# Another order of all steps, and another choice of units with prefilled masks, in a four-layer cross-attention kernel

### What is the reference?

```python
for b in range(16):                                # x[b], ctx[b]: 256 x 256
    # layer 0
    x = ln(x + attend(x, x, x, mask_self))         # "self"
    x = ln(x + attend(x, ctx, ctx, mask_cross))    # "cross"
    x = ln(x + relu(x @ W1.T + b1) @ W2.T + b2)
    # layer 1
    qn = ln(x); cn = ln(ctx)                       # "l1"
    x = qn + attend(qn, cn, cn) @ wo + bo
    # layer 2, window of 64 to either side, one key/value head
    a = attend(x, ctx, ctx, window) @ Wo + bo      # "l2"
    gate = silu(concat(a, x) @ Wg + bg)
    out = a * gate + x * (1 - gate)
    x = rms(out); x = x - mean_over_tokens(x)
    # layer 3
    x = x + attend(ln(x), ln(ctx), ln(ctx)) @ wo + bo     # "l3"
    x = x + gelu(ln(x) @ w1 + b1) @ w2 + b2
```

### What was edited?

The change touches three tables and no function. `PRIMED` primes other units: 36 of self instead of 40, 66 of cross instead of 56, 59 max units of l2 instead of 52 and 11 exp units of l2 instead of 13, in all 172 instead of 161. `PRIMES` is the list of the exp units that may be primed at its end, now units 0 to 3 of l2 where it was 0, 2, 3 and 5. `ORDER` is another string of the same 4373 characters. The steps of each lane keep their order among themselves; how the lanes are interleaved is new nearly everywhere. From the last batch's `l2.exp0` on, with which PE is alone with that batch, the steps on PE stand as before, and only which of its l2 units are primed differs.

```diff
 PRIMED = {
     ("self", "max"): (
-        "00010000 00010010 00001110 01100111 00000001 00000111 00010111 00001111 "
-        "01111111 00000001 00000000 00000000 00000000 00010111 01001011 00000100"),
+        "00000010 00001101 00001111 00000001 00000100 00000111 00000111 00010111 "
+        "01110110 00000001 00000001 00000000 00000000 00010111 01011100 00000010"),
     ("cross", "max"): (
-        "11100000 10011111 00000000 11011110 01000100 10000000 11011111 00110001 "
...
+        "10110100 11111110 00000000 01011110 11110000 11000000 10111111 10010001 "
...
     ("l2", "exp"): (
-        "00000000 10000000 00000000 00000000 00000000 10010000 00000000 00000000 "
-        "10100000 00000000 10100000 00000000 10010000 00000000 10100000 00100100"),
+        "00000000 00000000 00000000 10000000 00000000 11100000 00000000 00000000 "
+        "11110000 00000000 00000000 10000000 10000000 00000000 00000000 10000000"),
...
-    "l2.pre7 l2.pre6 l2.prx0 l2.prx2 l2.prx3 l2.prx5 "
+    "l2.pre7 l2.pre6 l2.prx0 l2.prx2 l2.prx1 l2.prx3 "
...
 ORDER = (
-    "AQ0sA0ss0S0A0Q0AA000QA0BA00001ABsAs0B0A00QA0Q0sAA00R0B101Q0110Q1110BsA11000s00BsRBA01R11R0R1A0RA1001"
...
+    "ss0QQsAAA0000Q00A000AQAAAA0QA2000ssAQ1B0SBRA00000QRRA10SB0B01s0110A0B1s01Bs0R01BARA0000101A111001sA0"
```

92 lines of the change are left out of this document (46 added, 46 removed).

### What did one profiled run look like?

How to read it: one execution, slowest core, us unless ns; L and a number is a source line. 1 busy time by engine, 2 the same in 40 slices (tenths; PEclk the granted TensorE clock), 3 DMA queues, 4 the chain that set the end, 5 groups by cost and what they waited for, 6 DMA issues and landing times.

```text
span 2370.6 us, 50134 instructions
## 1 busy us (share of the span) xinstructions
PE 2256.6 (95%) x18291; PEld 1715.8 (72%) x18291; DVE 1599.6 (67%) x3311; ACT 1297.4 (55%) x2723; POOL 517.9 (22%) x1120
## 2 busy tenths in 40 slices
PE   6999999999998999999999999999999999999966
PEld 4777777777776776877767677877778677777744
DVE  6767687775767677576675767676856767586432
ACT  3554556665464656656464656456465654654522
POOL 4221112231112232121212312111232211122100
PEclk9999999999999999999999999999999999999987
DMA  7322213321212133222122332122231321122100
GB/s 224 114 74 60 60 51 86 105 72 35 77 42 69 33 97 82 63 56 71 40 55 71 100 81 58 48 56 72 67 87 51 83 64 42 51 61 53 48 12 12
DMA packets 164242, 159.17 MB, mean 67 GB/s; under 512 B 17824, under 2 KB 162720, under 8 KB 162976
## 3 DMA queue, kind: packets, MB, share of 16 engines
q1 hardware_dynamic: 164000, 155.97, 24.0%
HBM read 35.71 MB, written 4.19 MB: 17 GB/s over the span
## 4 chain that ended last, share of the span: by engine, by line
PE 68%; issue 18%; DVE 5%; POOL 4%; POOLq 3%; ACT 2%; DVEq 1%; DMA 1%; SPq 0%; ACTq 0%
PE bank L1265 16%; PE bank L1255 12%; PE bank L1294 8%; PE bank L1347 7%; PE bank L1326 6%; PE bank L1290 3%; PE bank L1318 3%; PE bank L1246 3%; PE bank L1466 2%; DVE neg_max L1144 2%; PE bank L1321 1%; PE bank L1314 1%; POOL resid L781 1%; POOL rstd L771 1%; PE bank L1496 1%
## 5 line engine op out<-in xcount | busy, mean ns | idle before, releaser
L1144 DVE TENSOR_REDUCE neg_max<-bank 128x2 f32<-128x512 f32 (+1 forms) x1280 | 762.5, 655 | 217.6 <-PE bank L1294 210.7
L927 ACT ACTIVATE probs<-bank 128x512 f32<-128x512 f32 (+1 forms) x1280 | 645.9, 585 | 325.2 <-PE bank L1326 273.4
L1265 PE MATMUL bank<-par,hidden_t 128*128 128x256 f32 x1792 | 418.9, 384 | 6.3 <-ACT hidden_t L862 3.4
L1265 PEld LDWEIGHTS bank<-par,hidden_t 128*128 128x128 f32 x1792 | 334.1, 191 | 58.8 <-ACT hidden_t L862 9.3
L1326 PE MATMUL bank<-query_stack,key_stack 99*128 99x256 bf16 x2048 | 344.4, 274 | 7.2 <-DMA query_stack<-max_rows 4.0
L1294 PE MATMUL bank<-key_stack,query_stack 96*128 96x256 bf16 x2048 | 326.8, 276 | 16.2 <-issue 13.7
L1255 PE MATMUL bank<-tok_t,par 128*128 128x256 f32 x1408 | 334.6, 387 | 4.4 <-ACT tok_t L862 4.4
L1255 PEld LDWEIGHTS bank<-tok_t,par 128*128 128x128 f32 x1408 | 262.2, 193 | 42.6 <-ACT tok_t L862 7.1
L1294 PEld LDWEIGHTS bank<-key_stack,query_stack 96*128 96x128 bf16 x2048 | 195.9, 99 | 111.1 <-issue 33.4
L1347 PE MATMUL bank<-probs,values 128*17 128x256 f32 x4096 | 256.9, 382 | 1.8 <-DVE neg_max L1144 0.9
L1326 PEld LDWEIGHTS bank<-query_stack,key_stack 99*128 99x128 bf16 x2048 | 194.1, 98 | 62.1 <-issue 12.7
(11 more groups left out here) (167 smaller groups left out, 3271.9 us busy)
## 6 DMA issues: line engine op xcount, KB each, us to landing
query_stack<-query_pieces SPq DMA_DIRECT2D x480, 128.0 KB, 2.4
key_stack<-key_pieces SPq DMA_DIRECT2D x384, 128.0 KB, 2.4
c_in<-in_ctx SPq DMA_DIRECT2D x16, 256.0 KB, 3.3
tok_t<-in_x_features SPq DMA_DIRECT2D x16, 256.0 KB, 2.8
m_in<-in_mask_self SPq DMA_DIRECT2D x16, 256.0 KB, 3.1
x_in<-in_x SPq DMA_DIRECT2D x16, 256.0 KB, 3.1
ctx_t<-in_ctx_features SPq DMA_DIRECT2D x16, 256.0 KB, 3.1
m_in<-in_mask_cross SPq DMA_DIRECT2D x16, 256.0 KB, 3.4
```

The source lines that it names most:

```text
L927: a_.activation(probs[:, n % PROB_BUFS, k, :, 0:width(l)], bank[:, :, 0:width(l)], ACT.Exp, scale=SCALE[l]).then_inc(exped, 1)
L1144: v.tensor_reduce(neg_max[:, n % HALVES, t, 2 * (u % 4):2 * (u % 4) + 2], bank[:, :, 0:width(l)], AX.X, ALU.max, negate=True).then_inc(max ...
L1265: last = pe.matmul(bank[:, t, :], src[:, t * P:(t + 1) * P], weight, start=(t == 0 and n == 0), stop=(n == len(parts) - 1), skip_group_che ...
```

### How fast was the old version?

| | |
|---|---|
| median of 3 executions | 2375.08 us (2370.65 to 2376.75) |
| the profiled execution's own time | 2372.76 us |
| its span, first to last instruction | 2370.6 us |
| PE busy | 2256.6 us (95%) |
| PEld busy | 1715.8 us (72%) |
| DVE busy | 1599.6 us (67%) |
| ACT busy | 1297.4 us (55%) |
| POOL busy | 517.9 us (22%) |
| mean granted clock of PE | 0.984 of 2.4 GHz |

### What was expected?

PE was taken as the bound, busy 2256.6 of 2370.6 us. Terms 4.1 - 1.4 + 4.4 + 2.8 + 3.4 + 0.9 = 14.2 us off 2375.08 gave 2360.9 us; own range 2353 to 2367, overall range 2347 to 2376.

### Did it help?

New time over old: 0.9934, so faster.

The changed kernel takes 2358.78 us in the median of 4 runs (2357.82 to 2359.67) beside 2375.41 us for the kernel before (4 runs, 2370.65 to 2376.75): ratio 0.9934, 95% interval [0.9916, 0.9951]. So it is faster, by 16.6 and 21.1 us between the medians; 14.2 were forecast.

A forecast was written before the change was run, and what follows sets the result against it.

The forecast's parts named there:

- rival 1: The middle's other waits or low-clock stretches improve too: 24 us gained in all, 2351 us; chance 0.16.
- the two long waits: PE's waits in the middle: 3.28 us for batch 7's query copies, 3.47 us for batch 4's norm.
- Masks, 4.1 us off PE, 1.4 back: More primed units save PE mask matmuls, 4.1 us; one PE wait behind an ACT copy takes back 1.4.
- The start, 4.4 us: Batch 0: first scores 2.5 us earlier, plus 1.9 us of l2 keys moved into idle time.
- the features were to be 1.6 us late: Start: 416 KB more ahead of batch 0's features, so they come at about 8.0 instead of 6.36 us.
- Batch 7, 2.8 us and 3.4 of clock: At 925 us: added PE work covers 2.8 of a 3.28 us wait; the following low-clock stretch goes, 3.4 us.
- I take all of it as gained: Low-clock stretch after batch 7's wait: its whole 3.4 us counted as gain, with 0 as other bound.
- Batch 4, 0.9 us: At 753 us: two more exp units cut the 3.47 us norm wait to 2.6; the 1.7 us clock loss stays.
- The other waits of the middle, taken as 0: Some 50 us of mostly short PE waits, 60 to 2251 us: no net change, bounds 10 us either way.
- The end: From the last batch's l2.exp0 on, PE's steps stand as before: the end can't change, beyond 0.3 us of masks.
- Rival 2: The waits only move, a new stall appears and the start stays: 5 us gained, 2370 us; chance 0.25.
- Rival 3: Primed banks make ACT's copies and then PE wait, 6.7 us a place: slower, 2388 us with four; chance 0.13.

The follow-up runs named there:

- The second measurement: The unaltered changed kernel measured once more beside the kernel before: 2355.92 us (6 runs) against 2376.97 (11 runs), ratio 0.9913.
- e7_unprimed: e4_par6 with none of cross's 66 max units primed, 132 mask matmuls more on PE: 2372.81 us, ratio 1.0012 to the kernel before.
- e4_par6: Changed kernel with parameter group 6's load moved behind batch 1's six self query copies: 2352.25 us, ratio 0.9903 to the kernel before.
- e3_batch7: Kernel before with only the steps around batch 7's first cross scores reordered: 2372.87 us beside 2373.37, ratio 0.9992.
- e5_columns: e4_par6 with the 56 one-column matmuls of columns_l3 split into three places: 2352.59 us, ratio 0.9917 to the kernel before.
- e6_cover: e5_columns with row_l3 later and two exp units and a weigh step ahead of batch 0's cross.max0: 2349.95 us, ratio 0.9912 to before.
- r2_to960: Changed kernel with steps 335 to 1867 (about 160 to 960 us) in old order and priming: 2358.53 us, ratio 0.9945 to before.

### Why was the prediction right, and where it wasn't?

The direction, and the time within 2.1 us (2360.9 against 2358.78), were right. The second measurement, 5.0 us below the forecast and 21 below its own runs of before, puts the truth between the forecast and rival 1. That the sum came so near is partly luck: by the table above the start and the stretch of the two long waits gave some 6 us less than the sum had for them, masks included (7.3 where it had 13.2), and 3.2 of that came back between the ninth and the fifteenth `cross.q`, for which the sum had no such reason. Point by point:

- **Masks, 4.1 us off PE, 1.4 back.** The busy time of PE fell by 4.0 us, but that includes 2.1 us more in the first 60 us (43.50 against 41.42), where the keys, and the matmuls behind the wait at 48.85 us, run at the lower clock. `e7_unprimed` puts a unit of cross at 0.28 to 0.39 us where the sum had 0.42, which makes 2.8 to 3.8 of the 4.1, and can't rule out the whole. The wait on a primed copy that was taken as 1.4 us is one of 0.5 us in the changed kernel. Net right, within what was measured.
- **The start, 4.4 us: mis-sized.** The first scores came 2.15 us sooner (2.5 said), and the keys' 1.9 us went into the wait. One step on the way was wrong though it didn't show: the features were to be 1.6 us late behind 416 KB more, at about 8.0 us, but ACT's cast of them starts at 6.03 us (before: 6.36). What failed was the step "The start together: 4.4 us", which looked no further than batch 0: by 68 us, 1.0 is left, the wait at 48.85 us having taken 3.63 and its low clock 1.7. `e4_par6` shows the cause, a load put ahead of the copies of the next batch, and gives 4.3 us back at the first `cross.q`.
- **Batch 7, 2.8 us and 3.4 of clock: too much.** At its place both came (no wait, 1.00). Netted they did not: `e3_batch7` alone is worth 0.5 us, with 6.2 outside what its runs allow, and the third to the eighth `cross.q` are 3.8 us closer together where the sum had 7.1 with batch 4. Of the waits 1.7 us are left, so other waits of that stretch grew by some 2.5 us, and of the 3.4 us of clock at most the 2.1 us by which PE's busy time fell. "I take all of it as gained" counted the one stretch of low clock and not that such stretches come and go elsewhere (at 776 us, with the same instructions there). How much of the clock's term is lost can't be told.
- **Batch 4, 0.9 us.** 2.62 us of wait where 2.6 was said. The stretch behind it, said to stay at 1.7, costs 8 x 0.43 = 3.4 in the first trace and 1.7 in the second.
- **The other waits of the middle, taken as 0.** Here the sum was short, by little. Idle time from 60 us on is 49.8 us (53 said, 57.1 before to the same step, though 52.1 to 55.7 in the other traces of the old order). Between the ninth and the fifteenth `cross.q`, where the sum had 3.5 us of masks alone, the traces have 6.7: 2.3 of waits and 4.4 of busy time. Bounds of 10 us held. Which of the small waits shrank, and by which exchange of steps, no run here shows.
- **The end.** Taken as unchanged. From `l2.exp0` on it takes 102.7 us and took 104.6, but from 100.8 to 104.6 in the four traces with the old steps: no change is shown.
- **The rivals.** Rival 2 (the waits only move) holds in part: for the start, with the stall of 48.85 us, and for some 2.5 us of batch 7's stretch; the rest outweighed it. Rival 3 has nothing: no wait on a primed copy above 0.5 us. Rival 1 is partly true.

The Trainium skill (TensorE: Matmul & The Clock Gate, HAM oscillation) ties the lower clock to idle gaps of PE. The stretches behind the waits at 48, 752 and, before, 925 us agree. `e4_par6` doesn't: it has the clock at 0.57 with PE busy 12.00 of 12 us, and in `e5_columns` and `e6_cover`, without the run of 56 one-column matmuls, it stays at 1.00 there. So gaps aren't all that the clock goes by in this kernel.

The fastest kernels here are `e4_par6`, `e6_cover` and `e5_columns`, 0.9903, 0.9912 and 0.9917 of the kernel before. All three have the load of parameter group 6 behind the copies.

### What carries over to other kernels?

When a wait goes, follow the queue past it to the next two or three transfers that somebody waits for: a large load that is moved to fill a gap stands ahead of someone's copies. A gain at one place is worth its netted value at a later mark, so compare the same instruction of both kernels every few hundred us before calling it gained. Executions of one kernel differ by more than one such place is worth; where many variants share a stretch, the time between two marks in all their traces tells more than the medians of a few runs.

### What did the hardware show that was not expected?

- The granted clock falls though PE never waits: in eleven traces from 1.00 to 0.50 while 56 matmuls of 128x1 run back to back (7.3 to 8.7 us). In the two traces with 24 of them there it stays at 1.00.
- With a load of 1408 KB issued behind them, six copies of 128 KB land 2.3 to 3.0 us after their issue; with it ahead of them 6.7 to 7.1 us, and PE waits 3.63 us. The DMA engines are full either way (1.00 and 1.05).
- A wait of 2.80 us near 1202 us is in one trace and missing in that of a kernel with the same steps there (`r2_to960`). The end from the last batch's `l2.exp0` on, with the same steps, took 100.8 to 104.6 us in four traces. The times of one and the same kernel spread over 25 us (74 runs), those of the changed kernel over 9 (10 runs).
